# A decoder layer in 16 pipelined tiles: row maximum moved into the accumulator, clip moved behind the exponential

**Profiler page.** The page is one execution under the profiler, slowest core; times in us unless marked ns, Lnnn a source line. Parts: engine busy times, 40 slices in busy tenths (PEclk is TensorE's granted clock), DMA queues, the critical chain, the costliest instruction groups (busy, mean ns, idle before and its releaser), DMA issues. The chain is left out here.

```text
span 365.0 us, 10747 instructions
## 1 busy us (share of the span) xinstructions
PE 333.1 (91%) x3964; PEld 257.9 (71%) x3964; DVE 304.8 (83%) x772; ACT 207.1 (57%) x436; POOL 78.9 (22%) x196
## 2 busy tenths in 40 slices
PE   4969888999899999999999999999999999998985
PEld 3848675868686776868686868677685868696964
DVE  3387886999899797999999988979798899997962
ACT  2314955475766475766757564657566576755322
POOL 5101040131304031312223230403122130303110
PEclk9897996999999898999999989989898999999999
DMA  5940010111000000000010100101000100000000
GB/s 173 351 183 16 17 40 6 31 31 31 31 29 29 14 29 14 29 29 29 29 29 29 29 29 15 31 21 34 14 29 29 29 29 16 30 4 14 2 16 16
DMA packets 10964, 14.45 MB, mean 40 GB/s; under 512 B 1344, under 2 KB 9536, under 8 KB 10688
## 3 DMA queue, kind: packets, MB, share of 16 engines
q1 hardware_dynamic: 10656, 13.64, 11.5%
q10 hardware_dynamic: 288, 0.54, 0.5%
HBM read 12.07 MB, written 2.10 MB: 39 GB/s over the span
## 5 line engine op out<-in xcount | busy, mean ns | idle before, releaser
L588 PE MATMUL psum<-wgu_q,xqT 128*128 128x512 bf16 x128 | 41.1, 479 | 2.6 <-DVE scA L851 0.9
L270 POOL TENSOR_SCALAR vepsB<-mvB 128x1 f32<-128x1 f32 x16 | 3.5, 221 | 167.5 <-DVE mvB L693 167.5
L391 ACT ACTIVATE probA<-scA 128x512 f32<-128x512 f32 x32 | 18.7, 631 | 29.0 <-DVE scA L851 29.0
L478 PE MATMUL psum<-qbd,kT 32*64 32x128 f32 x512 | 27.3, 281 | 7.8 <-DVE fin L841 7.0
L445 ACT ACTIVATE hr<-hh,roundc,hsc 128x1024 f32<-128x1024 f32 x16 | 19.8, 1240 | 22.4 <-DVE hsc L909 22.4
L588 PEld LDWEIGHTS psum<-wgu_q,xqT 128*128 128x128 bf16 x128 | 13.4, 113 | 23.4 <-issue 15.9
L738 DVE SCALAR_TENSOR_TENSOR hh<-th,psum 128x512 f32<-128x512 f32 x32 | 21.9, 683 | 9.6 <-ACT th L398 8.7
L489 PE MATMUL psum<-identb 128*128 128x128 bf16 x410 | 26.1, 225 | 3.1 <-POOL roundc L244 2.4
L478 PEld LDWEIGHTS psum<-qbd,kT 32*64 32x64 f32 x512 | 18.5, 131 | 14.5 <-DVE fin L841 10.2
L489 PEld LDWEIGHTS psum<-identb 128*128 128x128 bf16 x410 | 24.6, 101 | 4.3 <-POOL roundc L244 2.4
L832 DVE TENSOR_REDUCE negmax<-psum 128x16 f32<-128x1024 f32 x16 | 19.6, 1224 | 6.5 <-PE psum L478 6.1
(11 more groups left out here) (133 smaller groups left out, 822.9 us busy)
## 6 DMA issues: line engine op xcount, KB each, us to landing
xin<-in_xs SPq DMA_DIRECT2D x16, 128.0 KB, 2.1
xres<-in_xs SPq DMA_DIRECT2D x16, 128.0 KB, 2.1
ctx_sb<-in_ctxT SPq DMA_DIRECT2D x16, 128.0 KB, 2.0
wgu_f<-in_wgu SPq DMA_DIRECT2D x1, 2048.0 KB, 9.9
out<-fin SPq DMA_DIRECT2D x16, 128.0 KB, 1.7
wdn_f<-in_wdn SPq DMA_DIRECT2D x1, 1024.0 KB, 12.0
vectors_sb<-in_vectors ACTq DMA_DIRECT2D x1, 514.5 KB, 4.0
wq<-in_wq SPq DMA_DIRECT2D x2, 256.0 KB, 8.2
```

The source lines that it names most:

```text
L478: last = pe.matmul(bank(bank0 + n)[b * S:(b + 1) * S, c * P:(c + 1) * P], rows_of[r:r + 32, c, b, :], cols_of[r:r + 32, c, b, :, :], start ...
L588: last = pe.matmul(bank(n), xqT[:, c, :], wgu_q[:, c, f0:f0 + HALF], start=(c == 0), stop=(c == CC - 1))
```

**Starting point.**

| what | before |
|---|---|
| time, median of 3 | 365.95 us |
| span of the profiled execution (its own time 365.69 to 365.97) | 365.0 us |
| TensorE matmuls busy | 333.1 us, 91% |
| VectorE busy | 304.8 us, 83% |
| ScalarE busy | 207.1 us, 57% |
| GpSimd busy | 78.9 us, 22% |
| row maximum, L832 (VectorE) | 16 of 1224 ns |
| subtraction of it, L851 (VectorE) | 32 of 672 ns |
| clip of the second scores, L860 (VectorE) | 16 of 1274 ns |
| up-projection, L588 (TensorE) | 128 of 479 ns |
| one round's timeline: rounding of the hidden row, L948 (VectorE) | 0.68 us |
| the same: scale and rounding of the feed-forward's input, L800 to L813 | 212.08 to 213.13 us |
| the same: small second rounding of it, L817 | 0.29 us |
| the same: last scores of self-attention, L478 (TensorE) | 212.03 to 212.50 us |

**Task.**

```python
x = x + attn(layernorm(x))          # softmax(where(causal, q k^T / 4, -inf)) v, then Wo
# cross-attention, keys from ctx:
scores = clip(q k^T / 4, -50, 50)
scores = clip(where(attend, scores, -10000), -50, 50)
probs = softmax(scores); probs = probs / (probs.sum() + 1e-8)
x = x + layernorm(rs * (probs v Wo + bo)) * gamma + beta
# feed-forward, each linear layer on quantised activations and ternary weights:
xq = clip(round(x * 127 / max|x|), -128, 127) / (127 / max|x|)
h = silu(a) * b,  (a, b) = halves of xq Wgu
x = x + quantised(h) Wdn
```

**Patch.**

- Self-attention: VectorE only finds the negated row maximum, earlier in its order. GpSimd cuts it into two bf16 halves (`nm`), TensorE transposes these, ScalarE copies them (`nmT`), and four matmuls against a constant 0/1 pattern (`spread`) add them to the scores in the accumulator. ScalarE takes the exponential from the accumulator in one instruction, and the up-projection waits for that.
- Cross-attention: ScalarE takes the exponential of the unclipped scores from the accumulator; GpSimd then clips it between `exp` of the bounds.
- Rounded integers are coded in the low 16 bits of a float (`CODED`); TensorE transposes these halves as bf16, and ScalarE turns the codes into integers when it copies them out. Two VectorE roundings go.
- All rounds are written out.

```diff
@@ -29,6 +30,11 @@
 ROUND = 1.5 * 2.0 ** 23
+
+
+CODE = 0x4300
+CODED = ROUND + CODE
+E_HI, E_LO = float(np.exp(CLIP * SCALE)), float(np.exp(-CLIP * SCALE))
 QMAX = 127.0
...
@@ -85,7 +90,11 @@
-        sc = {s: sb("sc" + s, [P, PC, CC * P]) for s in "AB"}
+        nm, nmT = sb("nm", [P, PC, 32], BF16), sb("nmT", [P, P], BF16)
+        spread = sb("spread", [P, PC, H // PC, S], BF16)
+
+
+        scB = sb("scB", [P, PC, CC * P])
         prob = {s: sb("prob" + s, [P, PC, CC * P]) for s in "AB"}
...
@@ -107,6 +115,12 @@
             return psum[:, n * BANK:(n + 1) * BANK].bitcast(BF16)[:, 0:width]
+
+        def codes(x):
+            return x[:].bitcast(BF16).rearrange("p (n two) -> p n two", two=2)[:, :, 0]
+
+        def bank_codes(n, width):
+            return psum[:, n * BANK:(n + 1) * BANK].bitcast(I16)[:, 0:width]
...
@@ -177,11 +191,7 @@
-            for i in range(-L, 2):
-                body(i, Tiles(eng, i))
-            with eng.Fori(2, NT - L) as i:
-                body(i, Tiles(eng, i))
-            for i in range(NT - L, NT + 1):
+            for i in range(-L, NT + 1):
                 body(i, Tiles(eng, i))
...
@@ -258,6 +269,10 @@
+                for part in range(2):
+                    step(pool.affine_select(out=spread[:], in_=spread[:], compare_op=ALU.not_equal, fill=1.0,
+                                            base=-(H // PC) * part, pattern=[[-32, PC], [-1, H // PC], [0, S]],
+                                            channel_multiplier=1))
                 for h in range(2):
...
@@ -291,8 +306,22 @@
                     pool.tensor_copy(x2c[:], x2[:]).then_inc(sems["x2_copied"], 1)
+                if live(i, A):
+                    parts = negmax[:].rearrange("p (r m) -> p r m", r=PC)
+                    need(pool, t, "negmax_ready", A)
+                    need(pool, t, "nm_t", A - 1)
+                    pool.tensor_copy(nm[:, :, 0:H // PC], parts).then_inc(sems["nm_hi"], 1)
+                    need(pool, t, "nm_hi", A)
+                    pool.tensor_tensor(nm[:, :, H // PC:2 * H // PC], parts, nm[:, :, 0:H // PC], ALU.subtract)\
+                        .then_inc(sems["nm_ready"], 1)
                 if live(i, L):
                     rsqrt(t, "A", L)
+                if live(i, BB):
+                    need(pool, t, "expB_done", BB)
+                    need(pool, t, "hi_copied", BB)
+                    need(pool, t, "pvB_done", BB - 1)
+                    pool.tensor_scalar(prob["B"][:], scB[:], hi_cur[:], E_LO, ALU.min, ALU.max)\
+                        .then_inc(sems["clip_done"], 1)
                 if live(i, A):
...
@@ -353,7 +382,7 @@
                     need(act, t, "down_done", CD - 1)
-                    act.activation(hT[:], bank16(6, F).rearrange("p (c t) -> p c t", c=FC), ACT.Copy)\
+                    act.activation(hT[:], bank_codes(6, F).rearrange("p (c t) -> p c t", c=FC), ACT.Copy, bias=-float(CODE))\
                        .then_inc(sems["hT_ready"], 1)
...
@@ -380,16 +409,18 @@
                     need(act, t, "up1_done", CT - 1)
-                    act.activation(xqT[:], bank16(7, C).rearrange("p (c t) -> p c t", c=CC), ACT.Copy)\
+                    act.activation(xqT[:], bank_codes(7, C).rearrange("p (c t) -> p c t", c=CC), ACT.Copy, bias=-float(CODE))\
                        .then_inc(sems["xqT_ready"], 1)
+                    need(act, t, "nm_t", A)
+                    need(act, t, "shifted", A - 1)
+                    act.activation(nmT[:], bank16(7, P), ACT.Copy).then_inc(sems["nmT_ready"], 1)
+                if live(i, A):
+
                     need(act, t, "p_t_1", A - 1)
-                    for g in range(2):
-                        half = slice(g * PC // 2, (g + 1) * PC // 2)
-                        need(act, t, f"sub{g}_done", A)
-                        last = act.activation(prob["A"][:, half], sc["A"][:, half], ACT.Exp, scale=SCALE)
-                    last.then_inc(sems["expA_done"], 1)
+                    need(act, t, "shifted", A)
+                    act.activation(prob["A"][:], four_banks(0), ACT.Exp, scale=SCALE).then_inc(sems["expA_done"], 1)
                 if live(i, CT):
...
@@ -398,9 +429,9 @@
-                    need(act, t, "clip_done", BB)
-                    need(act, t, "pvB_done", BB - 1)
-                    act.activation(prob["B"][:], sc["B"][:], ACT.Exp, scale=SCALE).then_inc(sems["expB_done"], 1)
+                    need(act, t, "stB_done", BB)
+                    need(act, t, "clip_done", BB - 1)
+                    act.activation(scB[:], four_banks(4), ACT.Exp, scale=SCALE).then_inc(sems["expB_done"], 1)
                 if live(i, A):
...
@@ -441,8 +472,8 @@
                     need(act, t, "hs4_done", CT)
-                    need(act, t, "hq_done", CT - 1)
-                    act.activation(hr[:], hh[:], ACT.Identity, bias=roundc[:], scale=hsc[:, 2:3])\
+                    need(act, t, "h_t", CT - 1)
+                    act.activation(hr[:], hh[:], ACT.Identity, bias=codedc[:], scale=hsc[:, 2:3])\
                        .then_inc(sems["hr_done"], 1)
...
@@ -531,9 +562,9 @@
                 if live(i, CD):
-                    need(pe, t, "hq_done", CD)
+                    need(pe, t, "hr_done", CD)
                     need(pe, t, "x1_ready", A - 1)
-                    transposes(bank16(6, F), hq, FC, identb).then_inc(sems["h_t"], 1)
+                    transposes(bank16(6, F), codes(hr), FC, identb).then_inc(sems["h_t"], 1)
                 if live(i, BB):
...
@@ -560,15 +591,27 @@
                 if live(i, CT):
-                    need(pe, t, "xq_ready", CT)
+                    need(pe, t, "xr_ready", CT)
                     need(pe, t, "xnT_B_ready", BB)
-                    transposes(bank16(7, C), xqC, CC, identb).then_inc(sems["xq_t"], 1)
+                    transposes(bank16(7, C), codes(xrC), CC, identb).then_inc(sems["xq_t"], 1)
                 if live(i, BB):
                         scores(4, kT, qbd, c, (0, 1))
+                if live(i, A):
+                    need(pe, t, "nm_ready", A)
+                    need(pe, t, "xqT_ready", CT)
+                    need(pe, t, "xnT_B_ready", BB)
+                    pe.transpose(bank16(7, P), nm[:].rearrange("p r j -> p (r j)"), identb[:]).then_inc(sems["nm_t"], 1)
+                    need(pe, t, "nmT_ready", A)
+                    for n in range(PC):
+                        last = pe.matmul(bank(n, CC * P), nmT[32 * n:32 * n + 32, :],
+                                         spread[32 * n:32 * n + 32, n].rearrange("p m k -> p (m k)"),
+                                         start=False, stop=True, skip_group_check=True, tile_position=(32 * n, 0))
+                    last.then_inc(sems["shifted"], 1)
+                if live(i, BB):
                     need(pe, t, "xqT_ready", CT)
...
@@ -582,7 +625,7 @@
                     for g in range(2):
-                        need(pe, t, f"sub{g}_done", A)
+                        need(pe, t, "expA_done", A)
                         for n, f0 in ((2 * g, g * HALF), (1 + 2 * g, F + g * HALF)):
...
@@ -618,7 +661,7 @@
                     need(pe, t, "pT1_ready", A)
-                    need(pe, t, "clip_done", BB)
+                    need(pe, t, "expB_done", BB)
...
@@ -761,8 +804,8 @@
                 step(dve.tensor_scalar(bors[:], bo_sb, rs_sb[:], None, ALU.mult))
-                step(dve.tensor_scalar(hi_all[:], mask_sb[:], 0.5, 2 * CLIP, ALU.is_gt, ALU.mult))
-                dve.tensor_scalar(hi_all[:], hi_all[:], CLIP, None, ALU.subtract).then_inc(s_par, 1)
+                step(dve.tensor_scalar(hi_all[:], mask_sb[:], 0.5, E_HI, ALU.is_gt, ALU.mult))
+                dve.tensor_scalar(hi_all[:], hi_all[:], E_LO, None, ALU.max).then_inc(s_par, 1)
                 dve.wait_ge(s_par, 1)
...
@@ -787,6 +830,8 @@
             def body(i, t):
+                if is_first(i, BB):
+                    weight_scales()
                 if live(i, CT):
...
@@ -795,6 +840,13 @@
                        .then_inc(sems["amax_ready"], 1)
+                if live(i, A):
+
+                    need(dve, t, "smax_done", A)
+                    need(dve, t, "nm_ready", A - 1)
+                    dve.tensor_reduce(negmax[:].rearrange("p (r m) -> p r m", r=PC), scA, AX.X, ALU.max,
+                                      negate=True).then_inc(sems["negmax_ready"], 1)
+                if live(i, CT):
                     need(dve, t, "amax_ready", CT)
...
@@ -810,27 +862,18 @@
                     need(dve, t, "xmul_ready", CT)
-                    dve.tensor_scalar(xrC[:], xcC[:], sx[:, 1:2], ROUND, ALU.mult, ALU.add)\
+                    need(dve, t, "xq_t", CT - 1)
+                    dve.tensor_scalar(xrC[:], xcC[:], sx[:, 1:2], CODED, ALU.mult, ALU.add)\
                        .then_inc(sems["xr_ready"], 1)
-                    need(dve, t, "xr_ready", CT)
-                    need(dve, t, "xq_t", CT - 1)
```

(50 more changed lines are left out.)

**Effect.** The changed kernel takes 421.19 us (median of four runs, 420.94 to 422.71), the kernel before 365.82 us: a ratio of 1.16, interval 1.149 to 1.171.

What follows compares the result with a forecast made beforehand. The serial chain from centring to reciprocal was taken as the bound: 9.0 to 13.3 us, less 0.35 returned, so about 3.9 us in each of 14 full rounds, 55 us, plus a little: 422 us, range 400 to 443.

Steps and rivals of the forecast that it cites:

- The chain counts, and the VectorE time that the change frees turns into waiting: Steady round, centring to reciprocal: this stretch sets the time, 4.3 us longer; 3.1 us of freed VectorE work become waiting.
- The terms up to the up-projection: Centring to up-projection: scores 1.3 us, maximum 1.22, scale 1.05, statistics 0.9, x2 copy 0.4 plus 0.1, halves 0.5, transpose-to-matmuls 1.0, exponential 1.17.
- Up-projection's first half 0.95 us: TensorE, after the first attention's exponential: the up-projection's first half takes 0.95 us, ahead of the tanh's 0.69.
- the clock as a risk: TensorE in the lengthened round: its longer waits may cost more clock; no size given.
- Clip on GpSimd about 1.6 us, then PV: Second attention, behind the second exponential: GpSimd's clip about 1.6 us, four times a quarter-width copy's 0.40, then PV 1.13.
- A round before of 19.11 us, a chain of 9.0: Steady state before the change: a round repeats after 19.11 us, and centring to reciprocal takes 9.0 us.
- a little: Partial rounds, outside the 14 full ones: a small unsized addition to the 55 us.
- Written-out rounds give next to nothing; the removed rounding of the hidden row gives 0.35 us: Round's end: the removed rounding returns about 0.35 us; written-out rounds next to nothing, VectorE showing no gap at the loop's end.
- The rival: Whole kernel: halves and clip overlap more, chain under 9 us, freed 3.5 us count fully: about 325 us; faster given 0.07.

**Why the prediction was right, and where two errors cancelled.**

The forecast was 422 us, the measurement 421.19. The main cause of the loss is the row maximum's new path: with this part alone (the clip back on VectorE) the kernel took 417.8 us, with the clip's part alone 368.5, with neither 354.2. The up-projection needs the accumulator banks of the first attention's scores, and these come free only after the maximum, its halves, a transpose, a copy, four matmuls and the exponential: 7.83 us after the centring instead of 5.06.

The centring is VectorE's subtraction of the mean from the feed-forward's input. PV is TensorE's product of the second attention's probabilities with its values, and VectorE takes the reciprocal of the row sums that come with it. The chain is the stretch of a round from the centring to that reciprocal; the forecast had it grow from 9.0 to 13.3 us in each of 14 full rounds. Its steps:

- *The chain counts, and the VectorE time that the change frees turns into waiting.* Right. VectorE works 51.9 us less, its idle time grew by 106 us, and it waits 85.7 us (9.6 before) for ScalarE's tanh.
- *The terms up to the up-projection.* Right: 7.6 us forecast, 7.83 measured. Among them GpSimd's copy of the feed-forward's input sum (x2), which lay ahead of the maximum's halves in its queue: with the halves made ahead of that copy their transpose came 0.87 us earlier, and the kernel took 404.2 us.
- *Up-projection's first half 0.95 us.* Mis-sized: 1.90 us in a steady round, since it ran at the lower clock (0.52 granted in the 7 us around it). The forecast named the clock as a risk but gave it no price. With unused matmuls in three of TensorE's waits the clock stayed full in nearly all rounds, the chain of a steady round fell from 14.24 to 12.76 us, and the kernel took 405.5 us: about 16 us of the time after go with the clock. One of those three places overwrote scores; with the other two alone the kernel took 411.5 us, since the clock still fell in 8 of the 14 rounds, and in the other 6 the chain was 12.83 us.
- *Clip on GpSimd about 1.6 us, then PV.* The sum came out by luck. The clip took 1.12 us, but PV began 0.52 us after its end, when TensorE had transposed the first attention's probabilities at the lower clock: 1.64 us from the clip's start to PV. With the clip put back alone the kernel took 417.8 us, and the interval of its ratio overlaps that of the 421.19. At full clock the clip's detour does count: with the row maximum put back the clip's part costs 14.3 us (368.5 - 354.2).
- *A round before of 19.11 us, a chain of 9.0.* This is the round at full clock; in half of the rounds the clock fell in the kernel before too. In the mean of the 14 rounds the chain was 9.92 us before and 13.99 after (14.24 in a steady round). The forecast was 0.9 us too short in the one and 0.7 in the other, so the growth, 4.3 us forecast and 4.07 measured, came out nearly right: in a round 3.9 us more were forecast and 3.69 measured. That is luck: with only one of the two errors the sum would have missed by some 10 us. Another 2.8 us come ahead of the first full round, for which the forecast had only "a little".
- *Written-out rounds give next to nothing; the removed rounding of the hidden row gives 0.35 us.* Wrong in its parts. From the reciprocal to the next centring the kernel before took 10.09 to 10.12 us in looped rounds and 9.83 to 9.87 in three of the four written-out ones, and after the change mostly 9.63: the loop's end cost 0.25 us and the rounding 0.22, together 0.47. The forecast saw no gap at the loop's end, but its own row of the centring (L793, at 211.19 us) has 0.25 us of idle time ahead of it, and in the written-out rounds there is none. With the coded integers and the written-out rounds alone the kernel took 354.2 us, ratio 0.963 to 0.982.

The rival (325 us, the freed VectorE time counting in full) needed a chain under 9 us; in full rounds none of these kernels with the new maximum had less than 11.6.

**What to carry to other kernels.**

Freeing the busiest engine helps only if the chain that it waits for does not grow: add up that chain, term by term and in each engine's own order, ahead of counting busy time. A longer detour may also lower TensorE's clock behind its waits, as here (1.90 us for 0.84 to 0.95), so price the stage after a new wait at both levels, and take the mean round, not the best one, as the base. Where one change has several parts, the harmless ones can hide a gain: here coded integers and written-out rounds alone beat the kernel before by 2 to 4%.

**What the runs showed of the hardware.**

- The granted clock fell after a stretch in which TensorE was busy for 1.58 of 4.00 us, although its longest single wait there was 1.36 us; with unused matmuls in it, 3.42 of 4.10 us busy, it stayed at 1.00. In the kernel before the same stretch was 3.31 of 4.00 us busy in a round in which it stayed at 1.00 and in one in which it fell, so the busy time of one stretch does not foretell it.
- GpSimd's clip of 128x1024 floats with two bounds took 1.12 us, less than VectorE's 1.27 us; VectorE read the accumulator and GpSimd a buffer, so the pair is not quite alike. The page "GPSIMD Engine Reference" of the Trainium skill ("Performance versus the Vector engine") gives both engines the same arithmetic throughput; the two durations agree with that roughly, and its "Key points", by which VectorE is about twice as fast elementwise, is not borne out for this pair.
- GpSimd's reciprocal root beside VectorE's rounding of the hidden row took 869 ns; with that rounding gone, 655 ns. The same page of the Trainium skill ("Key points") says that the two engines share their SBUF interfaces, and that they get in each other's way where VectorE's instruction uses two ports or reads two inputs from SBUF; the longer time beside the rounding agrees with that, but whether the rounding is such an instruction no run here shows.
